# Edge indices kept in one tile, and the normalisation's small operations shared by two chunks, in a kernel of four graph layers

### What does this kernel compute?

```python
h = maximum(layernorm(x), 0)
x = x + gatv2_twice_and_mlp(h, edges, edge_weight1)   # layers "a" (8 heads) and "b" (2 heads), then an MLP
h = maximum(layernorm(x), 0)
x = x + attention(h, edges)
h = maximum(layernorm(x), 0)
x = x + relation_messages(h, node_type, edges, edge_type)
h = maximum(layernorm(x), 0)
x = x + gatv2_batchnorm_gelu(h, edges, edge_attr_16)  # layer "g" (4 heads)

def gatv2(x, src, dst, edge_attr, Wl, Wr, We, att):
    z = leaky_relu((x @ Wl)[src] + (x @ Wr)[dst] + edge_attr @ We, 0.2)
    score = einsum('ehc,hc->eh', z, att)
    a = exp(score - segment_max(score, dst)[dst])
    alpha = a / (segment_sum(a, dst)[dst] + 1e-16)
    return segment_sum((x @ Wl)[src] * alpha, dst)
```

### What does the change do?

All edge indices are loaded to, or written by ScalarE into, one tile `at` on chip, and the gathers of a, b, g and of the relation stage take their index columns from it; the loads of indices go. For this the loops of GpSimd (and of ScalarE in a) are unrolled (`looped=False`). In a, SyncE's stages get new lags, and b stores `PSRC` for a later stage in one DMA. In a and g, `norm` does its 15 small operations once for two chunks, in the step of the odd chunk; L rises from 3 to 4, so that `norm` has lag 1, `normed` 2, `turned` 3, and `leaky`, `values`, `exponents` 4.

```diff
...
+def by_chunk(dram):
+    return dram.rearrange("(n p j) -> p n j", p=P, j=J)
...
-def flow(eng, stages, total=NCH, slots=2):
+def flow(eng, stages, total=NCH, slots=2, looped=True):
...
+    if not looped:
+        first = last = total
...
         @block.scalar
         def _(act):
+            for i, name in enumerate(("SRC", "DST")):
+                act.dma_start(C["at"][:, i, :].rearrange("p (n j) -> p n j", j=J), by_chunk(T[name])).then_inc(s_ids, 16)
...
-        L = 2 if wide else 3
+        L = 2 if wide else 4
...
+            bn = m.sb("bn", [P, 2 * PG, 6])
+            sm = m.sb("sm", [P, 6, 2 * PG])
...
-            def indices(n, k, q, old):
-                if old:
-                    hold(sp, S["spturn"], (s_g[k], NG * q))
-                for i, name in enumerate(idx_names):
-                    sp.dma_start(ix[k][:, i, :], words(T[name], n)).then_inc(s_ix[k], 16)
...
+            def stored(n, k, q, old):
+                if old:
+                    hold(sp, S["spturn"], (S["hn"], n - SL + 1))
+                sp.dma_start(xb[k][:, :, :, :], rows(T["XSD"], n).rearrange("p j (s d) -> p j s d", s=2)
+                             ).then_inc(s_xb[k], 16)
...
-            flow(sp, [(0, indices), (1, extras), (1, starts)], slots=SL)
...
+            def keep_rows(n, k, q, old):
+                hold(sp, S["spturn"], (s_g[k], NG * (q + 1)))
+                sp.dma_start(rows(T["XSD"], n).rearrange("p j (s d) -> p j s d", s=2), xg[k][:, :, :, 0:D]
+                             ).then_inc(s_xst[k], 16)
...
+            def keep_kinds(n, k, q, old):
+                hold(sp, S["spturn"], (S["at"], n + 1))
+                for i, name in enumerate(("KSRC", "KDST")):
+                    sp.dma_start(words(T[name], n), kind[k][:, i, :]).then_inc(s_gst[k], 16)
             if tag == "a":
+                flow(sp, [(2, extras), (2, starts), (2, keep_rows), (3, keep_kinds)], slots=SL)
...
+            elif tag == "b":
+                sp.dma_start(by_chunk(T["PSRC"]), C["at"][:, 0, :].rearrange("p (n j) -> p n j", j=J)).then_inc(s_ps, 16)
+                flow(sp, [(1, extras), (1, starts)], slots=SL)
+                sp.wait_ge(s_ps, 16)
+            else:
+                flow(sp, [(0, stored), (2, extras), (2, starts)], slots=SL)
...
             def gather(n, k, q, old):
-                hold(pool, S["turn"], (s_ix[k], 32 * (q + 1)))
...
-                            bass.IndirectOffsetOnAxis(ap=ix[k][:, i, j:j + 1], axis=0)).then_inc(s_g[k], 16)
-            flow(pool, [(0, gather)], slots=SL)
+                            bass.IndirectOffsetOnAxis(ap=C["at"][:, i, n * J + j:n * J + j + 1], axis=0)
+                            ).then_inc(s_g[k], 16)
+            flow(pool, [(0, gather)], slots=SL, looped=False)
...
             def norm(n, k, q, old):
...
+                if k % 2 == 0:
+                    return
+                ch1.at(2 * q + k // 2)
+                for h, c in enumerate((k - 1, k)):
+                    dve.wait_ge(s_g[c], NG * (q + 1))
+                    if tag == "g":
+                        dve.wait_ge(s_xb[c], 16 * (q + 1))
+                        ch1(v.tensor_tensor(xg[c][:, :, :, :], xg[c][:, :, :, :], xb[c][:, :, :, :], ALU.add))
+                    ch1(row_moments(nc, xg[c][:, :, :, 0:D].rearrange("p j s d -> p (j s) d"), bn[:, h * PG:(h + 1) * PG, :]))
+                if later(n, 2):
+                    dve.wait_ge(S["hn"], n - 1)
                 norm_factors(nc, ch1, bn, sm, S["ln"])
                 ch1.done()
...
-                stages = [(L, leaky), (L + 2, quotients), (L + 1, sums), (L, maximum), (L - 2, norm)]
+                stages = [(L, leaky), (L + 2, quotients), (L + 1, sums), (L, maximum), (L - 3, norm)]
...
             def normed(n, k, q, old):
-                act.wait_ge(S["ln"], n + 1)
+                act.wait_ge(S["ln"], 2 * q + k // 2 + 1)
...
-                    f(at[k][:, :, :], both(D + 1), ACT.Copy).then_inc(S["at"], 1)
+                    f(C["at"][:, :, n * J:(n + 1) * J], both(D + 1), ACT.Copy).then_inc(S["at"], 1)
...
-                stages = [(L, values), (L, features), (L - 1, normed), (L - 1, turned), (L, exponents), (L + 2, results)]
-            flow(act, stages, slots=SL)
+                stages = [(L, values), (L, features), (L - 2, normed), (L - 1, turned), (L, exponents), (L + 2, results)]
+            flow(act, stages, slots=SL, looped=tag != "a")
...
-                            bass.IndirectOffsetOnAxis(ap=ix[k][:, u, j:j + 1], axis=0)).then_inc(s_g[k], 16)
-            flow(pool, [(0, gather)], total=NB, slots=SL)
+                            bass.IndirectOffsetOnAxis(ap=C["at"][:, 0, (2 * n + u) * J + j:(2 * n + u) * J + j + 1], axis=0)
+                            ).then_inc(s_g[k], 16)
+            flow(pool, [(0, gather)], total=NB, slots=SL, looped=False)
...
+        C["at"] = m.sb("at", [P, 2, EF], I32)
...
```

More of the change, by code:

```diff
@@ L131, in flow @@
         step(t)
[L132 to L136, removed]
+    if looped:
+        with eng.Fori(first // slots, last // slots) as i:
+            for u in range(slots):
+                for s, fn, _ in stages:
+                    n = i * slots + (u - s)
+                    fn(n, (u - s) % slots, i + (u - s) // slots, True)
     for t in range(last, total + lag):
@@ L405, in index_block @@
         full = E // SF
-        s_sort, s_seed, s_cl, s_ld, s_tq, s_tp, s_tr, sorted_, s_so = (
-            m.sem(x) for x in "sort seed cl ld tq tp tr sorted so".split())
+        s_sort, s_seed, s_cl, s_ld, s_tq, s_tp, s_tr, sorted_, s_so, s_ids = (
+            m.sem(x) for x in "sort seed cl ld tq tp tr sorted so ids".split())
         lp = T["XL"].rearrange("n w -> (n w)").unsqueeze(1)
@@ L529, in _ @@
                 nc.scalar.activation(pay[cur][:, :], bp[:, :], ACT.Copy).then_inc(s_tr, 1)
+            act.wait_ge(s_ids, 32)
 def positions_block(nc, T):
@@ L611, in gat_block @@
         SL = 4
-        L = 2 if wide else 3
+        L = 2 if wide else 4
         slots = range(SL)
         NE = 18 if tag == "g" else 9
-        ix = [m.sb(f"ix{k}", [P, 2, J], I32) for k in slots]
         xg = [m.sb(f"xg{k}", [P, J, 2, XW if tag == "a" else W]) for k in slots]
@@ L636, in gat_block @@
         if not wide:
-            bn = m.sb("bn", [P, J * 2, 6])
-            sm = m.sb("sm", [P, 6, J * 2])
+            PG = J * 2
+            bn = m.sb("bn", [P, 2 * PG, 6])
+            sm = m.sb("sm", [P, 6, 2 * PG])
             hn = [m.sb(f"hn{k}", [P, J, 2, D]) for k in slots]
         if tag == "a":
-            at = [m.sb(f"at{k}", [P, 2, J], I32) for k in slots]
             kind = [m.sb(f"kind{k}", [P, 2, J], I32) for k in slots]
@@ L647, in gat_block @@
         bT, bT2, bZ, bX, bS, bD, bO = (m.ps(f"bank{b}", [P, CH]) for b in range(7))
-        s_ix, s_g, s_xb, s_ext, s_start, s_st, s_xst = (m.sems(x, SL) for x in "ix g xb ext start st xst".split())
+        s_g, s_xb, s_ext, s_start, s_st, s_xst = (m.sems(x, SL) for x in "g xb ext start st xst".split())
+        s_ps = m.sem("ps")
         names = "ln hn hT h z zs zt xl s ed ex den rec sum o div oE turn pturn spturn clear chz ch1 ch3 ch4 tail at"
@@ L652, in gat_block @@
         split = lambda t: t.rearrange("r (p j) -> r p j", j=J)
[L654 to L659, removed]
+        table = T[{"a": "XL", "b": "H1", "g": "D3"}[tag]]
         NG = 16 * J * 2
@@ L665, in _ @@
         def _(sp):
-            def indices(n, k, q, old):
+            def stored(n, k, q, old):
                 if old:
-                    hold(sp, S["spturn"], (s_g[k], NG * q))
-                for i, name in enumerate(idx_names):
-                    sp.dma_start(ix[k][:, i, :], words(T[name], n)).then_inc(s_ix[k], 16)
-                if tag == "g":
-                    if old:
-                        sp.wait_ge(S["hn"], n - SL + 1)
-                    sp.dma_start(xb[k][:, :, :, :], rows(T["XSD"], n).rearrange("p j (s d) -> p j s d", s=2)
-                                 ).then_inc(s_xb[k], 16)
+                    hold(sp, S["spturn"], (S["hn"], n - SL + 1))
+                sp.dma_start(xb[k][:, :, :, :], rows(T["XSD"], n).rearrange("p j (s d) -> p j s d", s=2)
+                             ).then_inc(s_xb[k], 16)
             def extras(n, k, q, old):
@@ L681, in extras @@
                 sp.dma_start(ext[k][:, :], src).then_inc(s_ext[k], 16)
[L682 to L690, removed]
             def starts(n, k, q, old):
@@ L695, in starts @@
                 sp.dma_start(start[k][:, :], line(T["START"], n, P)).then_inc(s_start[k], 16)
-            flow(sp, [(0, indices), (1, extras), (1, starts)], slots=SL)
+            def keep_rows(n, k, q, old):
[6 more added lines that the diff above has]
+                    sp.dma_start(words(T[name], n), kind[k][:, i, :]).then_inc(s_gst[k], 16)
             if tag == "a":
+                flow(sp, [(2, extras), (2, starts), (2, keep_rows), (3, keep_kinds)], slots=SL)
                 for k in slots:
```

(22 more changed lines are left out.)

### What did one profiled run look like?

How to read it: one execution, slowest core, us unless ns; L and a number is a source line. 1 busy time by engine, 2 the same in 40 slices (tenths; PEclk the granted TensorE clock), 3 DMA queues, 4 the chain that set the end, 5 groups by cost and what they waited for, 6 DMA issues and landing times. The chain is left out here.

```text
span 9336.4 us, 93606 instructions
## 1 busy us (share of the span) xinstructions
PE 4296.5 (46%) x12288; PEld 2313.1 (25%) x12288; DVE 6620.5 (71%) x20600; ACT 2830.9 (30%) x6861; POOL 4582.3 (49%) x4361
## 2 busy tenths in 40 slices
PE   0003455455456665776000988768846556300000
PEld 0001222222233333665000546623312222100000
DVE  2676777777567776887566998768868888877422
ACT  0002333333122222555343000144434444346200
POOL 1775555555566664554554000055456666323466
PEclk9997656655677776555555996588855555555555
DMA  4002444444333331112553003567634444323222
GB/s 150 1 1 48 67 68 69 66 68 65 69 72 76 75 76 42 37 37 46 92 97 77 1 4 90 144 111 130 126 85 97 94 94 99 101 87 112 74 82 77
DMA packets 976946, 701.93 MB, mean 75 GB/s; under 512 B 652413, under 2 KB 814874, under 8 KB 975352
## 3 DMA queue, kind: packets, MB, share of 16 engines
q1 hardware_dynamic: 619916, 379.92, 16.7%
q0 software_dynamic: 137984, 138.92, 12.4%
q10 hardware_dynamic: 218920, 181.82, 6.0%
HBM read 505.51 MB, written 228.04 MB: 79 GB/s over the span
## 5 line engine op out<-in xcount | busy, mean ns | idle before, releaser
L713 POOL DMA_INDIRECT a_xg<-t_XL,a_ix x784 | 852.4, 1087 | 713.5 <-issue 692.7
L713 POOL DMA_INDIRECT g_xg<-t_D,g_ix x784 | 795.2, 1014 | 519.0 <-issue 289.4
L713 POOL DMA_INDIRECT b_xg<-t_H,b_ix x784 | 825.8, 1053 | 444.1 <-issue 242.3
L1759 POOL DMA_INDIRECT f_dg<-t_D,f_ix x392 | 381.5, 973 | 1280.6 <-DMA f_ix<-t_PSRC 1120.3
L1102 POOL DMA_INDIRECT t_RANK<-m_place,m_at x392 | 384.3, 980 | 384.7 <-DMA m_place<-t_POS 274.1
L1287 POOL DMA_INDIRECT l_d<-t_D,l_ix x392 | 385.7, 984 | 324.7 <-DVE l_xs L1303 140.3
L2174 POOL DMA_INDIRECT out<-o_y,o_ix x392 | 387.5, 989 | 236.0 <-issue 187.8
L957 PE MATMUL a_bank<-a_zt,c_att1r 128*128 128x512 f32 x196 | 200.4, 1126 | 640.6 <-issue 331.2
L434 POOL DMA_INDIRECT t_XL<-ix_pv,ix_si x392 | 409.3, 1044 | 155.6 <-issue 132.4
L957 PE MATMUL g_bank<-g_zt,c_att3r 64*128 64x512 f32 x196 | 199.6, 1120 | 487.6 <-DVE g_zt L757 295.2
L842 ACT ACTIVATE a_hn<-a_xg,a_sm 128x64 f32<-128x64 f32 x784 | 270.2, 427 | 473.6 <-DVE a_sm L592 282.1
(11 more groups left out here) (423 smaller groups left out, 14714.4 us busy)
## 6 DMA issues: line engine op xcount, KB each, us to landing
t_XL<-in_nodes ACTq DMA_DIRECT2D x10, 2578.1 KB
t_XSD<-a_xg SPq DMA_DIRECT2D x98, 256.0 KB
a_start<-t_START SPq DMA_DIRECT2D x98, 256.0 KB
t_H<-a_oE ACTq DMA_DIRECT2D x98, 256.0 KB
b_start<-t_START SPq DMA_DIRECT2D x98, 256.0 KB
l_xb<-t_XSD SPq DMA_DIRECT2D x49, 512.0 KB
f_rl<-t_REL SPq DMA_DIRECT2D x49, 512.0 KB
g_xb<-t_XSD SPq DMA_DIRECT2D x98, 256.0 KB
```

What stands on the lines that cost most here:

```text
L713: nc.gpsimd.indirect_dma_start(xg[k][:, j, i, :], None, table, bass.IndirectOffsetOnAxis(ap=ix[k][:, i, j:j + 1], axis=0)).then_inc(s_g[k] ...
L1759: nc.gpsimd.indirect_dma_start(dg[k][:, u, j, :], None, T["D2"], bass.IndirectOffsetOnAxis(ap=ix[k][:, u, j:j + 1], axis=0)).then_inc(s_g[ ...
```

### How long did it take before?

| | |
|---|---|
| time, median of 3 runs | 9318.66 us (9309.84 to 9347.34) |
| profiled execution: time / span | 9338.45 us / 9336.4 us |
| busy: VectorE / GpSimd / TensorE matmul / ScalarE | 71% / 49% / 46% / 30% of the span |
| layer a: first and last leaky ReLU (line 757) | 792.1 and 2341.4 us |
| layer b: first and last gather (line 713) | 2373.9 and 3588.6 us |
| layer g: first and last leaky ReLU (line 757) | 6859.9 and 8085.5 us |
| gathers of a: busy / idle before them | 852.4 / 713.5 us over 784 |
| gathers of g: busy / idle before them | 795.2 / 519.0 us over 784 |
| hardware queue q1: packets, share of 16 engines' span | 619,916, 16.7% |

### What was predicted before the run?

Gather stalls were taken to bound a, VectorE g; the lost step adds waiting. g 260 us more, a 20 less, b 40 gained and 30 lost: +230 us, so 9550 us, range 9400 to 9640.

### What happened to the run time?

Change in run time: +7.4%.

The changed kernel takes 10010.38 us (median of ten, 9972.07 to 10056.83) against 9318.91 us for the kernel before in the same session: ratio 1.0741, 95% interval 1.0716 to 1.0765. It is slower, by 690 us.

The account below looks back on a forecast made before the run.

Parts of the forecast that it names:

- The norm's small operations halved: Layers a and g, VectorE: halving small operations of 3.3 us a chunk saves 1.6 us a chunk.
- VectorE waits after the norm for values of the next leaky ReLU: Layers a and g, even steps: VectorE's leaky ReLU waits while ScalarE uses the norm and makes values; 8.6 us in g.
- The size of that wait: Waiting for each pair of chunks on VectorE: 10.5 us in g, 9.3 us in a.
- 8.6 us in g in the step with the norm: Layer g, even steps: the way from norm to leaky ReLU, 7510.4 to 7519.0, no longer hidden under VectorE's other work.
- 1.9 us in the step without the norm: Odd steps: no norm covers exponentials and values, 1.06 + 0.59 us and hand-offs, so VectorE waits 1.9 us.
- VectorE's work in g: Layer g, a pair of chunks: 2 x 6.5 us of steps, 2 x 1.9 + 3.3 us of norm, 20.1 us.
- Layer a, 20 us less: Layer a: 22.4 us of work and 9.3 of waiting, 31.7 against 32; the new wait eats the unblocked gathers' gain.
- Layer b: Layer b: perhaps 40 us gained from unrolled gathers, 30 us lost to one store of 12,544 small packets ahead of loads.
- The other way: Rival: engines overlap, no wait arises; a gains 480 us, g 150, time 8690 us; no own chance, faster overall 0.12.

### Why was the prediction right in the main mechanism and wrong in the size?

The measured outcome, 690 us more, has one main cause: the pairing took away the step of slack between VectorE's norm and ScalarE's use of it. Before, the norm of a chunk was made one step ahead of its use; now, for the first chunk of each pair, in the same step. Since both engines work through their stages in order, VectorE's next leaky ReLU then waits for a relay: ScalarE applies the norm and copies the turned rows of the chunk before, TensorE projects these, and ScalarE makes the values from them. That wait was 8.5 us in all of layer a and 8.3 us in all of layer g before, and 700.0 and 663.3 us after. Giving the step back, by raising L from 4 to 5 (all lags but those of the norm and the loads grow by one) and nothing else, brought the changed kernel from 10010 to 9239 us; taking it away from a kernel with the index half alone and no pairing, by raising the norm's lag from 1 to 2, brought that from 9100 to 10675 us.

The profile showed a gap at every step on an engine that should be busy. The Trainium skill, "Perfetto Trace Analysis", section "Optimization Strategy", says that such consistent bubbles can mean that SBUF or PSUM lacks room for the next tile. Here the trace and the runs decide otherwise: with the same four buffers the wait fell to 124.9 us in a and 133.8 in g when only the lags were changed.

Point by point:

- *The norm's small operations halved, 1.6 us of VectorE a chunk saved.* Right: they took 3.5 us for two chunks instead of 3.3 for one, and VectorE's busy time fell by 268 us.
- *VectorE waits after the norm for values of the next leaky ReLU.* Right: the wait came with the lost step, in a kernel without pairing too, and all but the part in the steps without a norm went when the step was given back.
- *The size of that wait, 10.5 us for a pair of chunks in g and 9.3 in a.* This is the step that failed. It measured 663.3 / 49 = 13.5 us in g and 700.0 / 49 = 14.3 us in a, 3.0 and 5.0 us more a pair, about 390 us over both layers, of the 460 us by which the forecast of 9550 us fell short. Two terms of it were mis-sized.
  - *8.6 us in g in the step with the norm.* It measured 9.7 us in the mean. The 8.6 us were read off one chunk of the trace before, in which TensorE's projection took 2.83 us (7515.55 to 7518.38), partly at the upper of its two clock levels (granted clock 0.75). That chunk was not a typical one: the median of the 97 projections of g was 4.04 us before the change already, and 4.05 us after it, at the lower level (1.2 GHz). In one pair after, the projection took 4.04 us (8023.40 to 8027.44) and the wait was 9.80 us: the 1.2 us more are all there. And with the step taken away from a kernel without pairing, where the median was 2.86 us, the wait in g was 8.6 us. The relay was right, then, and one row of it was not.
  - *1.9 us in the step without the norm, for exponentials and values.* It measured 3.9 us in the mean in g (3.6 at the median) and 5.6 in a (4.5). The way was wrong: it leads through TensorE's projection, and the exponentials run beside it. In a pair of g, ScalarE's copy of the turned rows ends at 8033.55, the projection takes from 8033.79 to 8037.84, the values follow at 8037.95 and the leaky ReLU at 8038.58; the exponentials were done at 8035.82. In a, the projection stands besides behind the turning of the sums that VectorE made in the same step: the sums end at 1717.2, TensorE turns them and begins the projection at 1719.4, ScalarE's values follow at 1724.5 and the leaky ReLU at 1725.1.
- *VectorE's work in g, 20.1 us a pair.* Too low as well: 35.0 us a pair less 13.5 of waiting are 21.5 us, some 70 us more over the layer. The sum took steps in which VectorE works without a break, and set them against the mean of the layer before, which has short breaks in it (12.6 us a chunk against 11.7).
- *TensorE's clock.* The forecast had no term for it. The granted clock in g was 0.55 before and 0.50 after; TensorE sat idle for 15.14 us ahead of the projection at 8023.40. The Trainium skill, "TensorE: Matmul & The Clock Gate", section "Loop structure matters more than you think", says that the loop nest determines whether matmuls stay warm; the trace agrees in that the same matmuls of g, run under other lags, got granted clocks of 0.50, 0.55 and 0.58. A longer wait doesn't by itself mean a lower clock: the 0.58 belong to the kernel with the step taken away from every chunk, which takes 20.66 us a chunk in g. What sets the clock here stays open.
- *Layer a, 20 us less.* Wrong by 230 us, through the mis-sized wait: it took 1759.6 us instead of 1549.3. The index half does gain in a: with it alone a took 1257.3 us, and VectorE's waits for gathered rows fell from 321.8 to 10.6 us. The new wait took more than that.
- *Layer b, 40 us gained by unrolled gathers, 30 us lost to the one store of small packets.* The loss is right: 27.7 us more ahead of the first leaky ReLU, where the load behind the store was held for 36.75 us. The gain has about the right size, 62.3 us from the first to the last leaky ReLU (41 us with the index half alone), but its reason isn't shown: the gathers of b kept GpSimd busy for 825.8 us before and 829.9 us after, and no run separates the unrolled loop from the missing index loads.
- *The other way, in which the engines overlap, the wait doesn't arise and the time is 8690 us.* It did not come about. Even with the slack given back the time was 9239 us; pairing leaves VectorE's steps uneven (some 14 and 6.6 us of work by turns in g), and at the end of the short ones it waits for TensorE and ScalarE, 124.9 us in all in a and 133.8 in g.

The change thus joins a gain and a loss: with the index half alone the kernel took 9100 us against 9290 before, with the pairing alone 10144.

### What carries over to other kernels?

Where engines run fixed lists of stages in order, look at the lag between the stage that makes a value and the stage on another engine that uses it: where both come in one step, the whole relay between the two engines comes to lie bare, however few the operations. Work that is done for two chunks at once comes one step later for the first of them, so its use has to move one step later too; here a saving of 1.6 us a chunk was paid for with about 7 us of waiting. And take the length of a relay from many chunks, not from one, with every stage that stands ahead on each engine: the projection of g took 2.57 to 4.05 us in the kernel before.

### What did the hardware show beyond this?

One store of 12,544 packets of 16 bytes held up the issue of the next load on its queue for 36.75 us, and for 31.2 to 36.8 us in all four kernels that have this store. Unrolling GpSimd's loop left the cost of a gather as it was: in both kernels a gather of 128 rows takes 0.94 to 0.95 us at the median and 0.30 us lie between two of them.
